# Loads and stores of a convolution kernel counted on one semaphore for each group of an image

## The edit

Loads and stores no longer count on one semaphore each, but on seven each, one for each group of an image. The store waits only until its group is added. The wait for stores stands in front of the load now, and is for the store one cycle earlier, whose chunk the load overwrites. The wait of a store for the landing of a load is gone, as is the wait of each of the first loads into the ring for its own landing. Readers of a chunk wait for the count of the chunk's own semaphore.

```diff
-        x_loaded = sem("x_loaded")
-        y_stored = sem("y_stored")
+        x_loaded = [sem(f"x_loaded{k}") for k in range(GROUPS)]
+        y_stored = [sem(f"y_stored{k}") for k in range(GROUPS)]
...
-        def loaded(n, j):
-            return 16 * (group_no(n, j) - GROUPS + 1)
+        def loads_of(n):
+            return 16 * n
+        def stores_of(n):
+            return 16 * (n + 1)
...
             for k in range(GROUPS, AHEAD):
-                load(1, k - GROUPS, x_loaded)
-                sp.wait_ge(x_loaded, loaded(1, k - GROUPS))
-            START = 16 * (AHEAD - GROUPS)
-            sp.sem_inc(y_stored, START)
+                load(1, k - GROUPS, x_loaded[k - GROUPS])
...
-            def store(k, loads=True, earlier=True):
+            def store(n, j):
+                k = group_no(n, j)
                 sp.wait_ge(y_added, Y_START + y_no(k + 1, 1))
                 sp.sem_inc(sp_paced, 1)
-                if earlier:
-                    sp.wait_ge(y_stored, 16 * k + START)
-                    sp.sem_inc(sp_paced, 1)
-                    sp.wait_ge(x_loaded, 16 * k + START if loads else START + 16 * (CHUNKS - AHEAD))
-                    sp.sem_inc(sp_paced, 1)
                 sp.dma_start(out_chunks[k // GROUPS, :, :, bass.ds(k % GROUPS * CHUNK, CHUNK)],
-                             x_ring[:, :, bass.ds((k % RING) * CHUNK, CHUNK)]).then_inc(y_stored, 16)
-            def load_ahead(k):
+                             x_ring[:, :, bass.ds((k % RING) * CHUNK, CHUNK)]).then_inc(y_stored[j], 16)
+            def load_ahead(n, j):
+                k = group_no(n, j)
                 m = k + AHEAD
+                if not isinstance(k, int) or k > 0:
+                    sp.wait_ge(y_stored[j - 1], stores_of(n if j > 0 else n - 1))
+                    sp.sem_inc(sp_paced, 1)
                 sp.dma_start(x_ring[:, :, bass.ds((m % RING) * CHUNK, CHUNK)],
-                             x_chunks[m // GROUPS, :, :, bass.ds(m % GROUPS * CHUNK, CHUNK)]).then_inc(x_loaded, 16)
+                             x_chunks[m // GROUPS, :, :, bass.ds(m % GROUPS * CHUNK, CHUNK)])\
+                    .then_inc(x_loaded[(j + AHEAD) % GROUPS], 16)
...
-                    dve.wait_ge(x_loaded, loaded(image_ahead, k))
+                    dve.wait_ge(x_loaded[k], loads_of(image_ahead))
```

More of the change, by code:

```diff
@@ L297, in transpose @@
                                        fp[:, :, :].rearrange("p a m -> p (a m)")).then_inc(t_done, 16)
-            def store(k, loads=True, earlier=True):
+            def store(n, j):
+                k = group_no(n, j)
                 sp.wait_ge(y_added, Y_START + y_no(k + 1, 1))
                 sp.sem_inc(sp_paced, 1)
-                if earlier:
-                    sp.wait_ge(y_stored, 16 * k + START)
-                    sp.sem_inc(sp_paced, 1)
-                    sp.wait_ge(x_loaded, 16 * k + START if loads else START + 16 * (CHUNKS - AHEAD))
-                    sp.sem_inc(sp_paced, 1)
-                sp.dma_start(out_chunks[k // GROUPS, :, :, bass.ds(k % GROUPS * CHUNK, CHUNK)],
-                             x_ring[:, :, bass.ds((k % RING) * CHUNK, CHUNK)]).then_inc(y_stored, 16)
-            def load_ahead(k):
-                m = k + AHEAD
+                sp.dma_start(out_chunks[k // GROUPS, :, :, bass.ds(k % GROUPS * CHUNK, CHUNK)],
+                             x_ring[:, :, bass.ds((k % RING) * CHUNK, CHUNK)]).then_inc(y_stored[j], 16)
+            def load_ahead(n, j):
+                k = group_no(n, j)
+                m = k + AHEAD
+                if not isinstance(k, int) or k > 0:
+                    sp.wait_ge(y_stored[j - 1], stores_of(n if j > 0 else n - 1))
+                    sp.sem_inc(sp_paced, 1)
                 sp.dma_start(x_ring[:, :, bass.ds((m % RING) * CHUNK, CHUNK)],
-                             x_chunks[m // GROUPS, :, :, bass.ds(m % GROUPS * CHUNK, CHUNK)]).then_inc(x_loaded, 16)
+                             x_chunks[m // GROUPS, :, :, bass.ds(m % GROUPS * CHUNK, CHUNK)])\
+                    .then_inc(x_loaded[(j + AHEAD) % GROUPS], 16)
             def step(n, j, plain):
@@ L322, in step @@
                 if plain or g > 0:
[L323 to L326, removed]
+                    before = (n, j - 1) if j > 0 else (n - 1, GROUPS - 1)
+                    store(*before)
+                    if plain or g - 1 < CHUNKS - AHEAD:
+                        load_ahead(*before)
             def image(n, plain):
@@ L338, in _ @@
             image(N - 1, False)
-            store(CHUNKS - 1, loads=False)
-            sp.wait_ge(y_stored, START + 16 * CHUNKS)
+            store(N - 1, GROUPS - 1)
+            for j in range(GROUPS):
+                sp.wait_ge(y_stored[j], stores_of(N - 1))
         @block.gpsimd
@@ L524, in step @@
                     if j + ROUND_LEAD >= GROUPS:
-                        act.wait_ge(x_loaded, loaded(n + 1, j + ROUND_LEAD - GROUPS))
+                        act.wait_ge(x_loaded[j + ROUND_LEAD - GROUPS], loads_of(n + 1))
                     round_x(j + ROUND_LEAD, at, (0, 1))
@@ L759, in _ @@
             for k in range(STATS_LEAD - GROUPS):
-                dve.wait_ge(x_loaded, loaded(1, k))
+                dve.wait_ge(x_loaded[k], loads_of(1))
                 channel_stats(HW + k * CHUNK, k)
```

## The program it belongs to

```python
def _L0_conv_ref(x, W_conv, b_conv, wk, bk, wck, bck, wk2, bk2, wck2, bck2, W_fuse, b_fuse):
    f = relu(einsum('nchw,oc->nohw', x, W_conv) + b_conv)          # 512 -> 128 channels
    g = relu(x.mean((2, 3)) @ W_conv.T + b_conv)
    kern1 = ((g[:, :, None] * wk + bk) * wck + bck).reshape(N, CM, 5, 5)
    kern2 = ((g[:, :, None] * wk2 + bk2) * wck2 + bck2).reshape(N, CM, 3, 3)
    o1 = _dw_conv(f, kern1, dil=1, pad=2)                          # depthwise
    o2 = _dw_conv(f, kern2, dil=2, pad=2)
    y1 = einsum('nchw,oc->nohw', o1, W_fuse) + b_fuse              # 128 -> 256 channels
    y2 = einsum('nchw,oc->nohw', o2, W_fuse) + b_fuse
    return concatenate([y1, y2], axis=1)
x = x + _L0_conv_ref(group_norm(x, G=32), ...)
```

## Baseline

| | us |
|---|---|
| median of three runs | 1870.41 (1869.85 to 1870.62) |
| the profiled execution, its own time | 1874.72 |
| span of its profile | 1873.0 |
| busy PE (matmul) | 1748.1 (93%) |
| busy PEld (weight load) | 1566.8 (84%) |
| busy DVE / ACT / POOL | 1374.6 / 1267.4 / 1425.3 |
| DMA, share of 16 engines | 93.8%, 514.25 MB, mean 275 GB/s |
| granted TensorE clock, mean | 0.98 |

### One profiled run, no edit

The page is one execution under the profiler, slowest core; times in us unless marked ns, Lnnn a source line. Parts: engine busy times, 40 slices in busy tenths (PEclk is TensorE's granted clock), DMA queues, the critical chain, the costliest instruction groups (busy, mean ns, idle before and its releaser), DMA issues.

```text
span 1873.0 us, 57218 instructions
## 1 busy us (share of the span) xinstructions
PE 1748.1 (93%) x19630; PEld 1566.8 (84%) x19630; DVE 1374.6 (73%) x2392; ACT 1267.4 (68%) x2179; POOL 1425.3 (76%) x1325
## 2 busy tenths in 40 slices
PE   1899999999999999999999999999999999999997
PEld 1788888888888988888988888988888888888986
DVE  8577777777777777777777777777777777777754
ACT  1676666776676776676766666777677777667773
POOL 4677787887777877777877787777778777778783
PEclk9999999999999999999999999999999999999999
DMA  7699999999999999999999999999999999999976
GB/s 244 154 268 274 279 284 298 281 283 278 278 288 296 278 286 274 281 285 296 282 278 279 278 293 284 278 280 288 275 301 283 290 279 289 289 294 275 286 196 186
DMA packets 646003, 514.49 MB, mean 275 GB/s; under 512 B 416224, under 2 KB 645856, under 8 KB 645984
## 3 DMA queue, kind: packets, MB, share of 16 engines
q1 hardware_dynamic: 645984, 514.25, 93.8%
HBM read 205.92 MB, written 205.52 MB: 220 GB/s over the span
## 4 chain that ended last, share of the span: by engine, by line
DMA 42%; PE 29%; SPq 8%; issue 6%; POOL 6%; DVE 5%; ACT 2%; DVEq 0%; ACTq 0%; POOLq 0%
DMA x_ring<-in_x_dram 41%; SPq L309 4%; PE f_bank L781 3%; PE f_bank L782 3%; PE y_banks L781 3%; PE f_bank L783 3%; POOL fp L380 3%; PE y_banks L782 3%; PE y_banks L783 3%; POOL x_lo L373 3%; DVE stats L590 2%; PE even_bank L836 2%; PE even_bank L838 2%; PE even_bank L837 2%; SPq L296 2%
## 5 line engine op out<-in xcount | busy, mean ns | idle before, releaser
L373 POOL TENSOR_TENSOR x_lo<-x_ring,x_hi 128x448 fp32r<-128x448 f32 x896 | 926.9, 1068 | 257.3 <-ACT x_hi L485 257.0
L590 DVE BATCH_NORM_STATS2 stats<-x_ring 128x6 f32 (+1 forms) x896 | 512.4, 615 | 290.6 <-DMA x_ring<-in_x_dram 289.3
L718 DVE SCALAR_TENSOR_TENSOR x_ring<-y_banks,bfuse,x_ring 128x896 f32 (+3 forms) x512 | 516.2, 1018 | 103.5 <-PE y_banks L783 103.0
L380 POOL TENSOR_TENSOR fp<-f_pair,fp 128x896 f16<-128x896 f32 x224 | 424.9, 1897 | 109.6 <-ACT fp L506 109.1
L485 ACT ACTIVATE x_hi<-x_ring 128x448 fp32r (+1 forms) x896 | 444.4, 568 | 0.0
L836 PE MATMUL even_bank<-band_hi,ft 128*128 128x96 f16 (+3 forms) x3136 | 411.5, 203 | 6.1 <-DMA ft<-fp 6.1
L837 PE MATMUL even_bank<-band_lo,ft 128*128 128x96 f16 (+3 forms) x3136 | 410.0, 203 | 0.0
L838 PE MATMUL even_bank<-band_hi,ft 128*128 128x96 f16 (+3 forms) x3136 | 408.3, 202 | 0.0
L836 PEld LDWEIGHTS even_bank<-band_hi,ft 128*128 128x128 f16 x3136 | 298.3, 99 | 94.0 <-issue 85.5
L781 PE MATMUL f_bank<-x_hi,wn_hi 128*128 128x448 f32 (+1 forms) x896 | 356.9, 398 | 5.7 <-POOL wn_lo L399 4.4
L509 ACT ACTIVATE o_hi<-even_bank,o_scale 128x448 fp32r<-128x448 f32 x224 | 142.1, 635 | 314.6 <-PE even_bank L838 313.9
(11 more groups left out here) (107 smaller groups left out, 2567.7 us busy)
## 6 DMA issues: line engine op xcount, KB each, us to landing
x_ring<-in_x_dram SPq DMA_DIRECT2D x224, 896.0 KB, 6.4
out_dram<-x_ring SPq DMA_DIRECT2D x224, 896.0 KB, 4.7
ft<-fp SPq DMA_TRANSPOSE x224, 4.3
wconv_raw<-in_L_conv_W_conv_dram SPq DMA_DIRECT2D x1, 256.0 KB
wfuse_raw<-in_L_conv_W_fuse_dram SPq DMA_DIRECT2D x1, 128.0 KB
bfuse<-in_L_conv_b_fuse_dram SPq DMA_DIRECT2D x2, 0.5 KB
taps_row<-in_L_conv_wck_dram SPq DMA_DIRECT2D x2, 0.0 KB
taps_row<-in_L_conv_bck_dram SPq DMA_DIRECT2D x2, 0.0 KB
```

The lines of the kernel that those rows point to most:

```text
L373: pool.tensor_tensor(x_lo[:, s, t, 0:CHUNK], x_ring[:, t, bass.ds(at, CHUNK)], x_hi[:, s, t, 0:CHUNK].bitcast(F32), ALU.subtract).then_inc ...
L380: pool.tensor_tensor(fp[:, 1, :], f_all, fp[:, 0, :], ALU.subtract).then_inc(fl_ready, 1)
L590: ins = nc.vector.bn_stats(stats[:, t, bass.ds(BN * k, BN)], x_ring[:, t, bass.ds(at, CHUNK)])
L718: ins = nc.vector.scalar_tensor_tensor(xs, y_halves[:, h, :, lo:hi], bfuse[:, h:h + 1], xs, ALU.add, ALU.add)
```

## On the chip

Run time went down by 3.1%.

| | before | after |
|---|---|---|
| median, us | 1870.13 (1866.74 to 1870.62) | 1811.24 (1810.16 to 1814.64) |
| ratio after to before | | 0.9692, 95% interval 0.9674 to 0.971 |
| profiled execution, span | 1873.0 | 1810.2 |
| TensorE idle at `average_channels` | 89.5 | 50.7 |
| matmul busy time | 1748.1 | 1724.3 |

The time before is that of four runs here, the three ahead and one more. The change makes the kernel 59 us faster. The two spans differ by 62.8 us, and two lines of TensorE account for it: 38.8 us less idle time and 23.8 us less busy time for the same 19630 matmuls, 62.6 us together.

A forecast was written before the change was run, and what follows sets the result against it. TensorE runs back to back in steady cycles, and the rest is lost idling before L799 for a late load. Cutting 1.7 us x 31 = 53 us, taken somewhat lower for DMA, without the clock's up to 50, gave 1825 us, range 1785 to 1868.

The forecast's parts named there:

- The place of the loss: Before L799, where TensorE waits for channel statistics: the rest is lost there, 89.5 us over 32 times, 2.1 us per image.
- The idle term: TensorE's idle time before L799: 2.5 us shrink to about 0.8 with the chunk in time, 1.7 us x 31 = 53 us.
- The clock term: TensorE's matmuls behind the stall, granted clock 0.83, about 1.6 us more: up to 50 us gained if the clock stays up.
- The weight of the full DMA engines: DMA share 1.00 around the stall, 0.94 over the span: most transfers gain little, so somewhat less than 53 us.
- The loop: SyncE's queue: landing, store, load and 6.5 us to the next landing take 7.7 to 7.9 us; the change cuts this.
- The other side: With DMA full, store and load sit before the transposes, TensorE waits 0.3 us per image and more: 1880 us; slower 0.12.

## Review

### Why the prediction was right

The forecast was 1825 us, in a range of 1785 to 1868; 1811 us were measured, against 1870 before.

**The main cause.** Before, the store could go only when the load of the cycle in front had landed, and the next load stood behind that store in one queue. This brought the last chunk of each image's statistics late, and TensorE, which otherwise works nearly without a gap, idled for it and in many images then ran some matmuls at the lower clock. Two runs show it from both sides. With the wait put back alone in front of the store, the kernel took 1863.9 us, against 1874.7 for the kernel before on the same chip. In the kernel before, with the store still held and only the last group's statistics of each image taken from a chunk that was there already, it took 1815.6 us. The waits that this left in place, 123 us of held stores and 311 us of VectorE for other loads, cost next to nothing.

**The place of the loss: right.** The prediction put it at one point, where TensorE waits for the channel averages. TensorE's idle time there fell from 89.5 to 50.7 us, and its busy time from 1748.1 to 1724.3 us; together that is 62.6 of the 62.8 us between the two spans.

**The idle term: too large.** The prediction took the 2.5 us of the one image it looked at, of which 0.8 would be left, times 31: 53 us. The mean of an image was 2.1 us, as the same prediction had said; 0.9 us were left, and the gain was 38.8 us. What was left had been sized well; what it started from was not the mean.

**The clock term: present, left out of the central number, and half of what stood beside it.** "Up to 50 more" stood beside the sum but not in it. Before, the granted clock was 0.83 in a stretch with a stall of 2.5 us, and matmuls of 96 columns started 0.08 us apart, the level of 1.2 GHz, where 0.04 is usual. After a stall of 0.7 us it stayed at 1.00. The mean went from 0.980 to 0.996, and busy time fell by 23.8 us. The 50 us took the 1.6 us of the one image looked at for every image, but the lower clock did not follow every stall. TensorE's waits for channel averages from 860 to 960 us in the kernel before, and the stretch of 10 us with the next image's stall:

```profile
PE small_bank L799 <- DVE chan L659: 4.8, 2, 2.5
...
940.00:950.00 10.00, 7.72 (x89) 6.89 (x90) 8.11 (x23) 6.11 (x13) 6.92 (x10) 1.00 1.01 296
```

That stall was 2.3 us long, and the clock stayed at 1.00. In the 8 us behind each of the 31 stalls of the kernel before, the granted clock was 0.79 after 18 of them (1.7 to 2.9 us long) and 1.00 after 13 (1.0 to 2.3 us). The Trainium skill, in "TensorE: Matmul & The Clock Gate", section "Wait — 56ns, not 53.3ns?", gives the spacing of back-to-back matmuls as columns over 1.2 GHz when the clock is low and columns over 2.4 GHz plus about 2.5 ns when it is high: an estimate by that page is 80 and 42.5 ns for 96 columns, and the trace agrees with both.

**The weight of the full DMA engines: wrong.** The central number was cut from the 53 us because the DMA share was already 1.00 around the stall, so that earlier transfers would mostly stand in line. From 300 to 1700 us the share went from 0.97 to 1.00 and the rate from 284 to 295 GB/s, and a load took 6.3 us to land where it had taken 6.4. A share of 1.00 did not hold the gain back. The errors, an idle term too large by 14 us against a clock term of 23.8 left out and a cut for DMA, partly cancelled; that the forecast came within 14 us is in part luck.

**The loop: right, measured against too long a cycle, and shown to need the store in it.** The prediction had a loop of landing, store, load and landing of 7.7 to 7.9 us, and 7.63 us of work for TensorE in a cycle. What counts is the whole image: once in it the queue needs some 10 us, and the other six loads have to make this up. Without the hold they did, in 44.3 us; with it they took 46.5. That is 2.2 us in an image, and 62.8 / 31 = 2.0 us were gained in each. With the load alone held for the landing of the one in front, and the store free, the kernel took 1811.3 us, and the hold came to 1.7 us in all. The queue is what ties the two: while the store waits, the load behind it can't be issued. The Trainium skill, in "DMA: Bandwidth & Descriptors", section "Anatomy of one DMA — SWDGE (gpsimd) path", says that the DMA engines don't wait on semaphores and that any such wait happens on the issuing sequencer before dispatch (it describes transfers issued by GpSimd there; SyncE issues here). By this the trace agrees: the 118.5 us of waits for the load in front stood in SyncE's queue, ahead of the store.

**The other side: not seen.** The rival was that TensorE would wait for transposes, and 1880 us. After the change a transpose takes 4.1 us to land where it took 4.3, and TensorE waits 5.6 us for transposes where it waited 6.1. The wait that the change added, of a load for the store a cycle earlier, was taken to be over when it comes; it doesn't appear among SyncE's waits. It was not harmless in the other order: with load and store swapped, a store took 7.0 us to land, loads waited 179.6 us for stores, and the kernel took 1959.8 us. The store's own wait for the load in front was written into that kernel too, but SyncE's list shows no time for it.

**What stays open.** With both of the store's old waits back in their old places, and only the separate semaphores and the overlapping first loads left of the change, the kernel took 1860.3 us, 0.9925 of the kernel before (0.9895 to 0.9954). With the first loads waiting for themselves again, but the store free, nothing was lost (1811.8 us). So some 10 to 14 us come with the separate counts or the first loads while the store is held, spread over the run. In the kernel with 1860.3 us they are a slightly shorter stall before the channel averages (80.6 us in all against 89.5) and the busy time with it (5.9 us); what shortens it wasn't found.

### What to carry to other kernels

A wait in a shared DMA queue delays everything behind it, so ask of each wait which transfer it really protects, and put it directly in front of that one. Then look for loops in the queue, landing to issue to landing, and compare their length with what the busiest engine leaves for a round. Where one round of the period is long for another reason, take it out first: here seven rounds had 54.4 us, one needed 10.1, and the six others had 7.4 each, which a loop of 7.7 misses. When a stall of TensorE goes away, add what it costs at the lower clock behind it, and take both from the mean over all occurrences, not from the one that the timeline shows.

### What the runs showed of the hardware

- Of 31 stalls of TensorE of 1.0 to 2.9 us, one in some 57 us of dense work, 18 were followed by the lower clock for some 3 us; stalls of 0.7 us never were. The length alone did not settle it: of two stalls of 2.1 us, one was followed by it and one was not. Behind the stall of 2.5 us from about 882.5 to 885.0 us, the lower clock ran from 886.59 to about 889.9: it began 1.6 us after work had set in again.
- A store of 896 KB took 4.7 us to land in front of a load (5.0 in the kernel after) and 7.0 us behind one, in the kernel with the two swapped; the load took 6.4 (6.3) and 5.7 us.
- A DMA share near 1.00 did not mean that nothing more would go through: in the stretch from 300 to 1700 us the kernel before moved 284 GB/s at 0.97 and the kernel after 295 GB/s at 1.00. A load took 6.4 and then 6.3 us to land, a transpose 4.3 and 4.1, a store 4.7 and 5.0.
